# Phase 1 of an attention kernel: one shared order of steps replaced by one written order per engine

**Trace summary.** One profiled execution on the slowest core, in us unless ns is written; L12 is line 12 of the kernel. 1 busy time (PEld: TensorE's weight loads), 2 busy tenths in 40 slices (PEclk: granted clock), 3 DMA queues, 4 the chain that ended last, 5 costly groups with the idle time before them and its releaser, 6 DMA issues.

```text
span 3635.1 us, 71018 instructions
## 1 busy us (share of the span) xinstructions
PE 3193.6 (88%) x25536; PEld 2707.3 (74%) x25600; DVE 2321.0 (64%) x4397; ACT 1569.4 (43%) x2861; POOL 870.6 (24%) x1451
## 2 busy tenths in 40 slices
PE   4998989998799997999889998899988999889997
PEld 3778867787677876778767787677876778677786
DVE  5447864478644886448864488634886458854587
ACT  2334543345433454334543355433444335533354
POOL 0003520035200451004510055100550005500155
PEclk9999989999899999999999999999999999999999
DMA  4001120011200112001120011200111001210011
GB/s 177 1 1 47 46 94 1 13 35 46 94 1 24 33 40 91 1 25 35 46 82 1 25 35 47 82 1 30 35 53 71 1 30 41 78 39 1 30 41 47
DMA packets 64038, 147.70 MB, mean 41 GB/s; under 512 B 8336, under 2 KB 8336, under 8 KB 59152
## 3 DMA queue, kind: packets, MB, share of 16 engines
q1 hardware_dynamic: 47632, 114.58, 9.3%
q10 hardware_dynamic: 16128, 29.37, 2.1%
HBM read 106.17 MB, written 37.75 MB: 40 GB/s over the span
## 4 chain that ended last, share of the span: by engine, by line
PE 58%; DVE 13%; issue 11%; ACT 9%; POOL 5%; ACTq 1%; DMA 1%; POOLq 0%; SPq 0%; DVEq 0%
PE WORK L470 7%; PE WORK L472 6%; PE WORK L471 6%; PE EB L624 6%; PE SBANK L470 5%; PE SBANK L472 4%; PE SBANK L471 4%; PE EB L603 3%; PE EB L663 3%; PE EB L470 2%; PE WORK L592 2%; PE EB L471 2%; PE EB L472 2%; DVE MX L1021 2%; ACT ATH L907 2%
## 5 line engine op out<-in xcount | busy, mean ns | idle before, releaser
L284 POOL TENSOR_TENSOR TINY<-HALF 128x1 f32<-128x1 f32 x8 | 1.6, 194 | 1729.8 <-PE SBANK L472 1729.8
L1104 DVE TENSOR_TENSOR ETB<-WORK,ETB 128x512 fp32r<-128x512 f32 x256 | 176.7, 690 | 310.1 <-ACT ETB L843 308.7
L417 POOL TENSOR_TENSOR PR<-PR,SM 128x1024 f32<-128x1024 f32 x128 | 243.7, 1906 | 328.9 <-DVE SM L1138 319.7
L1042 DVE SCALAR_TENSOR_TENSOR KTL<-WORK,BIAS,KTH 128x512 fp32r<-128x512 f32 x128 | 96.0, 750 | 327.0 <-ACT KTH L792 327.0
L470 PE MATMUL SBANK<-XH,WQH 128*128 (+1 forms) x1024 | 303.8, 297 | 0.0
L433 POOL TENSOR_TENSOR ZB<-ZB,X 128x512 f32<-128x512 f32 x128 | 165.1, 1291 | 566.6 <-DVE ZB L1152 566.6
L472 PE MATMUL SBANK<-XH,WQL 128*128 (+1 forms) x1024 | 294.6, 288 | 0.0
L471 PE MATMUL SBANK<-XL,WQH 128*128 (+1 forms) x1024 | 294.2, 287 | 0.0
L834 ACT ACTIVATE E<-SBANK,NM 128x512 f32<-128x512 f32 x256 | 174.4, 689 | 144.0 <-DVE NM L1099 141.5
L470 PE MATMUL WORK<-XH,WKH 128*128 128x512 f32 x512 | 214.0, 418 | 24.1 <-DVE KTL L1042 15.7
L792 ACT ACTIVATE KTH<-WORK,BIAS 128x512 fp32r<-128x512 f32 x128 | 88.2, 689 | 331.6 <-PE WORK L472 319.4
(11 more groups left out here) (178 smaller groups left out, 9519.1 us busy)
## 6 DMA issues: line engine op xcount, KB each, us to landing
E<-_attn_hidden_states_dram SPq DMA_DIRECT2D x128, 256.0 KB, 3.2
XR<-_attn_hidden_states_dram SPq DMA_DIRECT2D x128, 256.0 KB, 2.6
out_dram<-ZB ACTq DMA_DIRECT2D x112, 256.0 KB, 2.2
WSH<-wv_split SPq DMA_DIRECT2D x8, 1024.0 KB, 6.5
WSL<-wv_split SPq DMA_DIRECT2D x8, 1024.0 KB, 8.5
WSH<-wo_split SPq DMA_DIRECT2D x8, 1024.0 KB, 4.8
WSL<-wo_split SPq DMA_DIRECT2D x8, 1024.0 KB, 6.8
out_dram<-ZB SPq DMA_DIRECT2D x16, 256.0 KB, 2.3
```

What stands on the lines that cost most here:

```text
L417: nc.gpsimd.tensor_tensor(pr, pr, SM[:, s, :].rearrange("p (h a) -> p h a", a=1).to_broadcast([P, HEADS, LM]), ALU.mult).then_inc(b_norm, 1)
L1104: nc.vector.tensor_tensor(ETB[:, c % 2, :, P:2 * P], w[:].rearrange("p (k m) -> p k m", k=4), ETB[:, c % 2, :, 0:P].bitcast(F32), sub).the ...
```

**Old kernel.**

| what | before |
|---|---|
| median of 3 runs | 3642.06 us (3639.3 to 3648.83) |
| profiled execution, its own time | 3636.95 us |
| its span | 3635.1 us |
| TensorE matmul busy | 3193.6 us (88%) |
| VectorE busy | 2321.0 us (64%) |
| ScalarE busy | 1569.4 us (43%) |
| GpSimd busy | 870.6 us (24%) |
| mean granted clock of TensorE | 0.972 |

**Task.**

```python
q, k, v = split(x @ Wqkv + bqkv)              # 16 heads of 32
q_l, k_l = means of q*scale and k over segments of 32 tokens   # 64 landmarks
attn1 = softmax(q @ k_l.T)                    # 2048 x 64
attn2 = softmax(q_l @ k_l.T)                  # 64 x 64
attn3 = softmax(q_l @ k.T)                    # 64 x 2048
V = attn2
for _ in range(6):                            # Moore-Penrose inverse
    KV = attn2 @ V
    V = 0.25 * V @ (13*I - KV @ (15*I - KV @ (7*I - KV)))
a = (attn1 @ (V @ (attn3 @ v))) @ Wout + bout
x = layernorm(x + a)
x = layernorm(x + int8_matmul(x, rhs))        # scales by row of x, by column of rhs
```

**Modification.** The generator of the one list is replaced by three lists written out as text. Each holds the same steps as before, those with work for its engine, in an order of its own. The ring of WORK banks follows TensorE's list. Projections (K, V) stand between other steps and not in fixed places of a pair; S steps of the next pair stand between ET and AV of this one. ScalarE's VT gets one more wait, on the AV of the pair before that still reads the rows of V that it overwrites. The steps' own instructions are unchanged.

```diff
--- before.py
+++ after.py
@@ -50,67 +50,52 @@
 PINV_DVE = [k - a for k, a in enumerate(PINV_ACT)]
 
 
-def phase1_steps():
-    pinv = list(enumerate(PINV))
-    def inverse():
-        return [("PINV", *pinv.pop(0))] if pinv else []
-    steps = []
-    for c in range(1, CH):
-        xt = [("XT", t) for t in range(max(4 * c, AHEAD), 4 * c + 4)]
-        steps += xt[:-1] + [("K", 0, c - 1)] + xt[-1:]
-    steps += [("V", 0, 0), ("LM",), ("K", 0, CH - 1), ("LMT",), ("VT", 0, 0)]
-    steps += [("V", 0, 1), ("SIM2",), ("VT", 0, 1)]
-    for c in range(CH):
-        steps += [("S", 0, c), ("M", 0, c)]
-    steps += [("V", 0, 2), ("MAX", 0)] + inverse() + [("EXP", 0, c) for c in range(CH)] + [("VT", 0, 2)]
-    for p in range(PAIRS):
-        g, more = p // 2, p + 1 < PAIRS
-        yt = [("YT", p - 1)] if p else []
-        sims = [[("S", p + 1, c), ("M", p + 1, c)] if more else [] for c in range(CH)]
-        top = [("MAX", p + 1)] if more else []
-        exps = [("EXP", p + 1, c) for c in range(CH)] if more else []
-        if p % 2:
-            if more:
-                fill = [[("K", g + 1, c)] for c in range(CH)]
-            else:
-                fill = [[("Q", 0)], [], [("Q", 1)], []]
-            steps += [("ET", p, 0)] + fill[0] + [("ET", p, 1)] + yt + fill[1] + [("AV", p, 0), ("ET", p, 2)]
-            steps += fill[2] + inverse() + [("AV", p, 1), ("ET", p, 3)] + fill[3] + inverse()
-            steps += [("AV", p, 2)] + sims[0] + sims[1] + inverse() + sims[2] + sims[3] + top + exps
-            steps += [("AV", p, 3), ("YC", p)] + ([("V", g + 1, 0)] if more else []) + inverse()
-        else:
-            v, vt = ([[(kind, g, c)] if (kind, g, c) not in steps else [] for c in range(CH)] for kind in ("V", "VT"))
-            steps += [("ET", p, 0)] + vt[0] + v[1] + inverse() + [("ET", p, 1)] + vt[1] + yt + [("AV", p, 0)]
-            steps += sims[0] + sims[1] + v[2] + [("ET", p, 2)] + inverse() + sims[2] + sims[3] + top + vt[2]
-            steps += [("AV", p, 1)] + exps[0:2] + v[3] + [("ET", p, 3)] + inverse() + exps[2:3] + vt[3]
-            steps += [("AV", p, 2)] + exps[3:4] + inverse() + [("AV", p, 3), ("YC", p)]
-    while pinv:
-        steps += inverse()
-    assert len(set(steps)) == len(steps)
-    return steps + [("SIM1", 0), ("YT", PAIRS - 1), ("SIM1", 1), ("MFIN",)]
-STEPS = phase1_steps()
-RING = [s for s in STEPS if s[0] in ("K", "V", "VT", "ET", "YT")]
+def steps(text):
+    found = []
+    for word in text.split():
+        kind = word.split(":")[0] if ":" in word else word if word in ("SIM2",) else word.rstrip("0123456789.")
+        at = [int(n) for n in word[len(kind):].lstrip(":").split(".") if n]
+        found.append(("PINV", at[0], PINV[at[0]]) if kind == "PINV" else (kind, *at))
+    assert len(set(found)) == len(found)
+    return found
+PE_STEPS = steps("""
+XT8 XT9 XT10 XT11 K0.0 XT12 V0.0 XT13 XT14 XT15 VT0.0 K0.1 V0.1 V0.2 VT0.1 LM VT0.2 V0.3 LMT K0.2 K0.3 SIM2 V1.0
+VT0.3 S0.0 S0.1 S0.2 PINV0 S0.3 PINV1 PINV2 ET0.0 S1.0 ET0.1 S1.1 PINV3 ET0.2 AV0.0 K1.0 ET0.3 S1.2 S1.3 AV0.1
+K1.1 K1.2 K1.3 AV0.2 ET1.0 AV0.3 PINV4 ET1.1 S2.0 AV1.0 YT0 PINV5 ET1.2 AV1.1 ET1.3 S2.1 S2.2 S2.3 VT1.0 V1.1
+V1.2 VT1.1 AV1.2 AV1.3 PINV6 VT1.2 V1.3 YT1 PINV7 ET2.0 S3.0 ET2.1 PINV8 VT1.3 S3.1 ET2.2 AV2.0 S3.2 AV2.1 ET2.3
+S3.3 K2.0 K2.1 K2.2 AV2.2 K2.3 V2.0 AV2.3 ET3.0 S4.0 ET3.1 PINV9 S4.1 AV3.0 YT2 VT2.0 AV3.1 PINV10 ET3.2 S4.2
+V2.1 AV3.2 ET3.3 PINV11 S4.3 VT2.1 V2.2 PINV12 ET4.0 AV3.3 ET4.1 S5.0 S5.1 PINV13 VT2.2 V2.3 YT3 PINV14 AV4.0
+VT2.3 ET4.2 S5.2 PINV15 ET4.3 S5.3 AV4.1 K3.0 AV4.2 AV4.3 PINV16 K3.1 PINV17 V3.0 YT4 PINV18 ET5.0 K3.2 PINV19
+K3.3 PINV20 ET5.1 S6.0 V3.1 VT3.0 AV5.0 AV5.1 S6.1 ET5.2 S6.2 ET5.3 PINV21 S6.3 VT3.1 AV5.2 V3.2 PINV22 V3.3
+VT3.2 PINV23 AV5.3 ET6.0 S7.0 PINV24 ET6.1 S7.1 VT3.3 PINV25 ET6.2 AV6.0 S7.2 ET6.3 S7.3 AV6.1 PINV26 AV6.2
+PINV27 YT5 AV6.3 ET7.0 ET7.1 Q0 ET7.2 AV7.0 AV7.1 ET7.3 Q1 YT6 AV7.2 AV7.3 PINV28 YT7 SIM1:0 PINV29 SIM1:1
+PINV30 MFIN
+""")
+ACT_STEPS = steps("""
+XT8 XT9 XT10 XT11 K0.0 XT12 V0.0 XT13 XT14 VT0.0 K0.1 XT15 V0.1 V0.2 VT0.1 VT0.2 LM V0.3 LMT K0.2 K0.3 SIM2 V1.0
+VT0.3 PINV0 PINV1 EXP0.0 EXP0.1 ET0.0 EXP0.2 ET0.1 ET0.2 EXP0.3 K1.0 ET0.3 EXP1.0 K1.1 EXP1.1 EXP1.2 EXP1.3 K1.2
+K1.3 ET1.0 YC0 ET1.1 ET1.2 ET1.3 VT1.0 PINV5 EXP2.0 V1.1 VT1.1 V1.2 VT1.2 PINV6 YC1 EXP2.1 V1.3 EXP2.2 ET2.0
+ET2.1 VT1.3 EXP2.3 ET2.2 ET2.3 K2.0 K2.1 EXP3.0 K2.2 EXP3.1 EXP3.2 K2.3 V2.0 ET3.0 YC2 ET3.1 VT2.0 PINV10 ET3.2
+EXP3.3 V2.1 ET3.3 VT2.1 PINV11 EXP4.0 EXP4.1 V2.2 YC3 ET4.0 ET4.1 VT2.2 EXP4.2 V2.3 EXP4.3 VT2.3 ET4.2 ET4.3
+PINV15 YC4 EXP5.0 K3.0 PINV16 K3.1 V3.0 ET5.0 EXP5.1 K3.2 K3.3 ET5.1 EXP5.2 EXP5.3 V3.1 VT3.0 PINV20 ET5.2 ET5.3
+VT3.1 PINV21 V3.2 EXP6.0 EXP6.1 EXP6.2 EXP6.3 V3.3 VT3.2 YC5 ET6.0 ET6.1 VT3.3 PINV25 ET6.2 ET6.3 EXP7.0 PINV26
+EXP7.1 EXP7.2 EXP7.3 ET7.0 ET7.1 YC6 ET7.2 Q0 ET7.3 Q1 YC7 SIM1:0 PINV30 SIM1:1 MFIN
+""")
+DVE_STEPS = steps("""
+XT8 XT9 XT10 K0.0 XT11 XT12 XT13 VT0.0 XT14 K0.1 XT15 VT0.1 VT0.2 LMT K0.2 K0.3 SIM2 M0.0 M0.1 M0.2 M0.3 MAX0
+VT0.3 PINV2 ET0.0 M1.0 ET0.1 ET0.2 M1.1 K1.0 M1.2 M1.3 MAX1 ET0.3 PINV3 K1.1 K1.2 K1.3 YC0 ET1.0 PINV4 ET1.1 YT0
+M2.0 ET1.2 ET1.3 M2.1 M2.2 M2.3 MAX2 VT1.0 VT1.1 VT1.2 YC1 YT1 PINV7 ET2.0 ET2.1 M3.0 M3.1 VT1.3 ET2.2 ET2.3
+K2.0 PINV8 M3.2 M3.3 MAX3 K2.1 K2.2 K2.3 ET3.0 YC2 ET3.1 PINV9 YT2 VT2.0 M4.0 M4.1 ET3.2 M4.2 ET3.3 M4.3 MAX4
+VT2.1 PINV12 YC3 ET4.0 ET4.1 VT2.2 PINV13 YT3 PINV14 M5.0 VT2.3 M5.1 ET4.2 ET4.3 M5.2 M5.3 MAX5 K3.0 K3.1 PINV17
+YC4 YT4 ET5.0 PINV18 PINV19 K3.2 K3.3 ET5.1 VT3.0 M6.0 M6.1 ET5.2 ET5.3 VT3.1 M6.2 M6.3 MAX6 PINV22 PINV23 VT3.2
+ET6.0 YC5 PINV24 ET6.1 VT3.3 M7.0 M7.1 M7.2 M7.3 MAX7 ET6.2 ET6.3 YT5 PINV27 YC6 ET7.0 ET7.1 ET7.2 Q0 ET7.3 YT6
+Q1 YC7 PINV28 YT7 SIM1:0 PINV29 SIM1:1 MFIN
+""")
+RING = [s for s in PE_STEPS if s[0] in ("K", "V", "VT", "ET", "YT")]
 WORK_BANK = {s: n % 2 for n, s in enumerate(RING)}
 WORK_LAST = {s: RING[n - 2] if n >= 2 else None for n, s in enumerate(RING)}
 
@@ -520,7 +505,7 @@
                                  QL[:, q[0], q[1]], KLH[:, g, :], KLL[:, g, :], True, True)
                     mm.then_inc(b_ready, 1)
 
-                for st in STEPS:
+                for st in PE_STEPS:
                     kind = st[0]
                     if kind == "XT":
                         transpose_x(b, st[1])
@@ -777,7 +762,7 @@
                     act.wait_ge(b_sub, b * TILES + i * 2 + s + 1)
                     nc.scalar.activation(PR[:, s, :], PR[:, s, :], ACT.Exp, scale=SCALE).then_inc(b_exp, 1)
 
-                for st in STEPS:
+                for st in ACT_STEPS:
                     kind = st[0]
                     w = WORK[WORK_BANK[st]] if st in WORK_BANK else None
                     if kind == "XT":
@@ -801,6 +786,8 @@
                     elif kind == "VT":
                         _, g, c = st
                         act.wait_ge(vt_ready, b * (G * CH) + g * CH + c + 1)
+                        if g:
+                            act.wait_ge(av_ready, b * (PAIRS * CH) + (2 * g - 1) * CH + c + 1)
                         nc.scalar.copy(VHL[:, 4 * c:4 * c + 4, :, 0:64], w[:].rearrange("p (k q d) -> p k q d", k=4, q=2)
                                        ).then_inc(vt_hi, 1)
                     elif kind == "LM":
@@ -1024,7 +1011,7 @@
                     nc.vector.tensor_tensor(PR[:, s, :].rearrange("p (h m) -> p h m", m=LM), sims,
                                             spread(MX[:, s, :], P, HEADS, LM), sub).then_inc(b_sub, 1)
 
-                for st in STEPS:
+                for st in DVE_STEPS:
                     kind = st[0]
                     bank = WORK_BANK.get(st)
                     w = WORK[bank] if bank is not None else None
```

**Predicted.** TensorE sets phase 1's time. Banks 7.6 plus landmarks 2.3, minus transposes 1.5 and inverse 2, give 6.4 us; 2.5 from small waits makes about 9 a sequence, 72 in all: 3570 us, range 3530 to 3618.

**Effect.** Change in run time: -6.5%.

The changed kernel takes 3405.78 us (median of 4 runs, 3401.56 to 3410.34) against 3642.5 us: ratio 0.9348, 95% interval 0.9331 to 0.9366. It is 236.7 us faster, 29.6 us for each of the 8 sequences; the forecast was 72 us.

A forecast was written before the change was run, and what follows sets the result against it.

The forecast's parts named there:

- only the idle time can change: Phase 1, TensorE: no instruction added or removed, so its 21.2 us idle in each of 8 sequences caps the gain, 170 us.
- the waits that were not named: TensorE's small waits in phase 1 that the profile rows leave out: another 2.5 us gained for each sequence.
- 9.6 us for banks: TensorE's waits for a WORK bank (YT behind K and ET, projections behind ET): 9.6 us falls to about 2.
- the landmarks' 2.3 us: SIM2's wait for the landmarks should go, with K0.2 and K0.3 between LMT and SIM2: 2.3 us gained.
- the transposes of x at the start: XT8 to XT11 ahead of K0.0, each waiting for VectorE's sum: wait rises from 2.5 us to 4.
- the inverse's steps: PINV1 and PINV2, PINV26 and PINV27, PINV30 and MFIN stand close: about one 0.69 us eviction each, 2 us lost.
- The strongest way to the other side: Evictions held behind M or MAX in VectorE's list, plus lower clock: loss of 4 us a sequence, about 3674 us; slower 0.08.
- a lower clock behind the first transposes: Start of phase 1: a lower clock for the idle stretch behind XT8, part of the losing case of about 3674 us.

**Why the prediction was wrong.**

The direction and the mechanism were right; the size was wrong: 72 us forecast, 237 us measured, and the time lies below the range of 3530 to 3618 us.

**The main cause.** TensorE bounds the first phase, and it stood in short waits, mostly for one of the two PSUM banks (WORK) that ScalarE and VectorE evict one after the other. Its new order puts a projection or at least two shorter steps between a bank's write and its next use, where the old one had a single short step 12 times, and these waits are gone: TensorE's waits in the first phase of one sequence fell from 24.2 to 6.6 us, and in the middle of the phase it is busy 20.00 of 20.00 us. With TensorE's order put back and the two other engines in orders of their own, the kernel took 3638.4 us, no gain clear of noise. With TensorE's new order and one list shared by all three it took 3492.7 us, 150 us of the gain. With orders of their own for the two others at the two ends of the phase besides, it took 3411.4 us, all but 6 us of the gain. So TensorE's order is what the gain needs, and the others' own orders add 81 us once it is there. Moving seven YT steps alone in the old order gave 56 us.

**The step that failed first: only the idle time can change.** The prediction put a ceiling of 170 us on the gain, 21.2 us of TensorE's idle time in each of 8 sequences, and the real gain is above it. The stretch behind it ended at 1166 us, where GpSimd clears the matrices for the second phase; TensorE's first phase runs on to 1195 us and has 24.7 us idle. More weighs that busy time was put at nothing: it fell by 6.5 us in the first phase of the third sequence, from 222.2 to 215.7 us, with the same matmuls. The clock did not do this (4.8 and 4.9 us at 1.2 GHz). It goes with 26 waits before and 9 after: 0.38 us for each of 17, as the matmuls of a run overlap and those at a pause do not. That this is the price of a pause is an estimate from the difference of the two kernels. Over sequences 2 to 8 the fall is 7.8 us a sequence, of which an estimated 1.3 us is the clock, half of the 2.5 us less that TensorE works at 1.2 GHz.

**The term most mis-sized: the waits that were not named.** They were said to give 2.5 us a sequence; they were 9.8 us and gave 8.4. ET's wait for the exponentials (2.3 us), projections behind K (2.2), the last product's wait for Y (1.9) and ET behind ET (1.4) went altogether. The waits named one by one came out near the forecast: 9.6 us for banks, put at 2, became 0; the landmarks' 2.3 us went; the transposes of x at the start, put at 4 us, wait 3.8 us; of the inverse's steps put at 2 us, two wait 0.7 us each and the third pair nothing, 1.4 us. Banks 9.6, landmarks 2.3, transposes -1.3, inverse -1.4 and the rest 8.4 make the 17.6 us between 24.2 and 6.6, where the forecast had 9. With 6.5 us of busy time, 4.3 us in the second phase and 0.5 us of gaps too short for a row, that is the 28.9 us by which the third sequence became shorter.

**The second phase** was put at nothing and has the same code, yet it became 3.5 us a sequence shorter, 28 of the 230 us between the two spans; in the third sequence it went from 200.2 to 195.9 us. TensorE worked 125 us at 1.2 GHz in the second phases before and 88 us after. Half of the difference, an estimated 19 us, is most of the 28. Why the clock was granted more often there was not tested.

**Where the gain does not come from.** The front of the phase, with the landmarks, is at most a fifth: with the old front put back the kernel took 3456.1 us, 50 us more, and that has a new wait of 12.4 us where the two orders meet.

**The strongest way to the other side** was that three orders bind each other, an eviction held behind another engine's step. It did not happen in the three lists: of TensorE's waits, 6.6 us a sequence, none is for a WORK bank. Its other half, a lower clock behind the first transposes, did happen: in the third sequence the first matmuls of K0.0, behind waits of 3.8 us, last 0.63 us in place of 0.39. Held evictions are what happens with one list: with TensorE's new order and one shared list throughout, the kernel took 3492.7 us. The version with own orders at the ends is 81 us faster, and three waits are the largest part, 48 us over the run. In each ScalarE or VectorE has a step that is not ready ahead of one that TensorE waits for: the last transposes of x ahead of VT0.0 (2.1 us of wait a sequence), the maxima of the last pair behind its neighbour's ET (1.9 us), an exponential ahead of the last step of the inverse (2.7 us). TensorE also worked 135 us in place of 185 us at 1.2 GHz, which makes an estimated 25 us. The places were changed together, with a few smaller ones beside them, so none has a price of its own. The lists differ in the pairs between as well, and that is worth no more than the last 6 us.

**What to carry to other kernels.**

Where the busiest engine is 90% busy, list all its short waits over a whole period of the work, found by its own instructions and not by another engine's marks, and sum the rows not named too: here the rows left out were two fifths of the wait. Idle time is no ceiling of what fewer waits can give, as the busy time shrinks with them. A ring of two banks was cured here by the order of the engine that fills it, with a long step or several short ones between write and reuse, and not by the one other order tried for those that empty it. Lists of their own for the emptying engines paid where a step that is not ready stands ahead of one that the busiest engine wants, which here were three places at the ends.

**What the runs showed of the hardware that was not expected.**

- A pause of TensorE costs busy time beside its idle time: in the third sequence 17 fewer waits went with 6.5 us less busy time, 0.38 us for each, at the same granted clock (0.99 over the phase in both kernels). The ends of matmuls in the profile are modelled, so how a pause divides into idle and busy time is less sure than the sum of both, 24.6 us for 17 waits.
- The granted clock falls to 1.2 GHz in the midst of the phase, not only at its ends. In the third sequence of the kernel before TensorE was busy 7.67 of 10 us from 980 to 990, and from 990 to 1010 it was busy 17.36 of 20 us, with a granted clock of 0.91 over these 20 us:

```profile
990.00:1010.00 20.00, 17.36 (x163) 14.04 (x162) 12.24 (x24) 9.37 (x21) 0.00 (x0) 0.91 0.00 1
```

  Over the run the low level was granted for 206.0 us before and 143.3 us after, and TensorE was busy in 176 and 117 us of them. At half the speed that makes an estimated 29 us of the 237 us, 19 of them in the second phase. No run tested the clock by itself.
